# Leaving out the waits that an earlier wait of the same engine already covers, in a kernel of attention and MLP over pairs of heads

## The edit

A Python helper, run while the programs are written out, remembers for each engine and semaphore the highest count waited for so far. A wait is written out only where its count is higher than that. It is put around the waits of TensorE, VectorE and ScalarE (and of the helpers shared with other engines); only some `wait_ge` calls with a computed pair stay as they are. No data operation, order, buffer or increment changes. The core of the diff; all other places have the same form:

```diff
+        passed = {}
+
+        def fresh(eng, semaphore, count):
+
+            if count <= passed.get((id(eng), id(semaphore)), -1):
+                return False
+            passed[id(eng), id(semaphore)] = count
+            return True
+
         def wait_drained(eng, segment, b, *units):
...
             for bank, count in last.items():
-                eng.wait_ge(drained[bank], count)
+                if fresh(eng, drained[bank], count):
+                    eng.wait_ge(drained[bank], count)
...
             def fill(segment, b, unit):
...
                 if before > 0:
-                    pe.wait_ge(drained[bank], before)
+                    if fresh(pe, drained[bank], before):
+                        pe.wait_ge(drained[bank], before)
                 if attended[0] > 0:
-                    pe.wait_ge(oT_copied, attended[0])
+                    if fresh(pe, oT_copied, attended[0]):
+                        pe.wait_ge(oT_copied, attended[0])
...
             def turn(n, slots):
-                pe.wait_ge(probs_ready, n + 1)
+                if fresh(pe, probs_ready, n + 1):
+                    pe.wait_ge(probs_ready, n + 1)
                 if n > 0:
-                    pe.wait_ge(pT_copied, n)
+                    if fresh(pe, pT_copied, n):
+                        pe.wait_ge(pT_copied, n)
...
             def attend(segment, b, n, slots, ps_out):
-                pe.wait_ge(pT_copied, n + 1)
+                if fresh(pe, pT_copied, n + 1):
+                    pe.wait_ge(pT_copied, n + 1)
                 if n > 0:
-                    pe.wait_ge(oT_copied, n)
+                    if fresh(pe, oT_copied, n):
+                        pe.wait_ge(oT_copied, n)
                 if ps_out is ps_units:
                     for bank in range(BANKS):
-                        pe.wait_ge(drained[bank], in_banks[bank])
+                        if fresh(pe, drained[bank], in_banks[bank]):
+                            pe.wait_ge(drained[bank], in_banks[bank])
...
             def copy_out(n, slots, ps_out):
-                dve.wait_ge(oT_ready, n + 1)
+                if fresh(dve, oT_ready, n + 1):
+                    dve.wait_ge(oT_ready, n + 1)
```

More of the change, by code:

```diff
@@ L549, in square_low @@
             if i == 1:
-                eng.wait_ge(hid_low, FT * (B - 1))
-            else:
-                eng.wait_ge(low, count - 1)
+                if fresh(eng, hid_low, FT * (B - 1)):
+                    eng.wait_ge(hid_low, FT * (B - 1))
+            else:
+                if fresh(eng, low, count - 1):
+                    eng.wait_ge(low, count - 1)
             if i >= FT + 2:
-                eng.wait_ge(last_low[i % 2], (i - FT) // 2)
+                if fresh(eng, last_low[i % 2], (i - FT) // 2):
+                    eng.wait_ge(last_low[i % 2], (i - FT) // 2)
             eng.tensor_tensor(square, hid_relu[:, i % 2, cols], hid_relu[:, i % 2, cols],
                               ALU.mult).then_inc(squared, 1)
-            eng.wait_ge(squared, count)
-            eng.wait_ge(hid_high, FT * (b - 1) + i + 1)
+            if fresh(eng, squared, count):
+                eng.wait_ge(squared, count)
+            if fresh(eng, hid_high, FT * (b - 1) + i + 1):
+                eng.wait_ge(hid_high, FT * (b - 1) + i + 1)
             if i < FT:
@@ L572, in final @@
             sp2 = spikes(n)[:, half, :].rearrange("p (t d) -> p t d", t=2)
-            eng.wait_ge(gate_b_loaded, 16 * n + 16)
-            eng.wait_ge(y_free, 2 * n + half + 3)
+            if fresh(eng, gate_b_loaded, 16 * n + 16):
+                eng.wait_ge(gate_b_loaded, 16 * n + 16)
+            if fresh(eng, y_free, 2 * n + half + 3):
+                eng.wait_ge(y_free, 2 * n + half + 3)
             eng.tensor_tensor(sp2, sp2, gate_b[:, :].unsqueeze(1).to_broadcast([P, 2, D]),
                               ALU.mult).then_inc(out_chain, 1)
-            eng.wait_ge(out_chain, 2 * n + half + 1)
+            if fresh(eng, out_chain, 2 * n + half + 1):
+                eng.wait_ge(out_chain, 2 * n + half + 1)
             eng.tensor_tensor(sp2, sp2, x2_rows(n)[:, 2 * half:2 * half + 2, :], ALU.add).then_inc(final_ready, 1)
@@ L901, in drain @@
                 bank, before = bank_use(segment, b, unit)
-                act.wait_ge(filled[bank], before + 1)
+                if fresh(act, filled[bank], before + 1):
+                    act.wait_ge(filled[bank], before + 1)
                 return ps_unit[bank], drained[bank]
@@ L1005, in exp_step @@
                 if a == 0:
-                    act.wait_ge(min_ready, n + 1)
+                    if fresh(act, min_ready, n + 1):
+                        act.wait_ge(min_ready, n + 1)
                 if n == 0 and a == 0:
-                    act.wait_ge(low_made, 1)
-                    act.wait_ge(zeros_made, 2)
+                    if fresh(act, low_made, 1):
+                        act.wait_ge(low_made, 1)
+                    if fresh(act, zeros_made, 2):
+                        act.wait_ge(zeros_made, 2)
                 for part in range(2):
@@ L1027, in copy_pT @@
             def copy_pT(n, slots):
-                act.wait_ge(pT_ready, n + 1)
+                if fresh(act, pT_ready, n + 1):
+                    act.wait_ge(pT_ready, n + 1)
                 if n == 0:
-                    act.wait_ge(zero_rows_stored, 16)
-                    act.wait_ge(out_zeroed, 32)
-                else:
-                    act.wait_ge(oT_ready, n)
+                    if fresh(act, zero_rows_stored, 16):
+                        act.wait_ge(zero_rows_stored, 16)
+                    if fresh(act, out_zeroed, 32):
+                        act.wait_ge(out_zeroed, 32)
+                else:
+                    if fresh(act, oT_ready, n):
+                        act.wait_ge(oT_ready, n)
                 if slots[0] < LIGHT:
@@ L1136, in unit @@
                 if u == first_projected(segment):
-                    pe.wait_ge(xT_high, 2 * b + 4)
-                    pe.wait_ge(xT_low, 2 * b + 4)
+                    if fresh(pe, xT_high, 2 * b + 4):
+                        pe.wait_ge(xT_high, 2 * b + 4)
+                    if fresh(pe, xT_low, 2 * b + 4):
+                        pe.wait_ge(xT_low, 2 * b + 4)
                 if kind in ("Q", "K", "NQ", "NK"):
@@ L1169, in unit @@
                     duos = DUOS * light_batch(segment, b, u)
-                    pe.wait_ge(oT_copied, duos + (duo_of(LIGHT - T + i) + 1 if kind == "LX" else LIGHT // 2))
+                    if fresh(pe, oT_copied, duos + (duo_of(LIGHT - T + i) + 1 if kind == "LX" else LIGHT // 2)):
+                        pe.wait_ge(oT_copied, duos + (duo_of(LIGHT - T + i) + 1 if kind == "LX" else LIGHT // 2))
                     for p in range(PAIRS):
@@ L1174, in unit @@
                 elif kind in ("HO", "HX"):
-                    pe.wait_ge(oT_copied, DUOS * b if kind == "HO" else DUOS * b + duo_of(SLOTS - 1) + 1)
+                    if fresh(pe, oT_copied, DUOS * b if kind == "HO" else DUOS * b + duo_of(SLOTS - 1) + 1):
+                        pe.wait_ge(oT_copied, DUOS * b if kind == "HO" else DUOS * b + duo_of(SLOTS - 1) + 1)
                     for p in range(PAIRS):
@@ L1240, in project @@
                 if i == 0:
-                    pe.wait_ge(y_free, 2 * b)
+                    if fresh(pe, y_free, 2 * b):
+                        pe.wait_ge(y_free, 2 * b)
                 if half != 1:
-                    pe.wait_ge(hid_high, n + 1)
+                    if fresh(pe, hid_high, n + 1):
+                        pe.wait_ge(hid_high, n + 1)
                     pe.wait_ge(*low_made_of(segment, b, i))
@@ L1378, in iteration @@
                     wait_drained(pe, segment, b, *PROJECTED_AHEAD)
-            pe.wait_ge(consts_made, 6)
-            pe.wait_ge(c_loaded, 16)
+            if fresh(pe, consts_made, 6):
+                pe.wait_ge(consts_made, 6)
+            if fresh(pe, c_loaded, 16):
+                pe.wait_ge(c_loaded, 16)
             ps, full_bank = fill("setup", 0, ("SC", 0))
@@ L1419, in drain @@
                 bank, before = bank_use(segment, b, unit)
-                dve.wait_ge(filled[bank], before + 1)
+                if fresh(dve, filled[bank], before + 1):
+                    dve.wait_ge(filled[bank], before + 1)
                 return ps_unit[bank], drained[bank]
@@ L1442, in center @@
                 elif tiles.start == 0:
-                    dve.wait_ge(mod_a_loaded, 16 * n)
-                dve.wait_ge(mv1_ready, n + 1)
+                    if fresh(dve, mod_a_loaded, 16 * n):
+                        dve.wait_ge(mod_a_loaded, 16 * n)
+                if fresh(dve, mv1_ready, n + 1):
+                    dve.wait_ge(mv1_ready, n + 1)
                 for t in tiles:
@@ L1451, in modulate @@
             def modulate(n):
-                dve.wait_ge(ln_chain, 3 * n + 2)
-                dve.wait_ge(rstd1_ready, n + 1)
+                if fresh(dve, ln_chain, 3 * n + 2):
```

(60 more changed lines are left out.)

195 lines of the change are left out of this document (130 added, 65 removed).

## The program it belongs to

```python
mod = (_silu(L0_c) @ L0_wmod).reshape(L0_c.shape[0], 6, 1, -1)
sa, ca, ga, sb, cb, gb = (mod[:, 0], ..., mod[:, 5])
h = _layernorm(x) * (1 + ca) + sa
x = x + ga * attention(h)     # local windows of 3 x 64 keys, plus 256 routed queries and keys, 8 heads of 64
h = _layernorm(x) * (1 + cb) + sb
x = x + gb * mlp(h)           # square(relu(h @ W_fc.T)) @ W_proj.T, then 5 spiking steps, their mean
```

## The kernel as it stood

| what | before |
|---|---|
| median of 3 runs, us | 888.31 |
| profiled execution, us | 886.48 |
| its span, us | 884.5 |
| TensorE matmul busy, us | 778.7 (88%) |
| TensorE weight load busy, us | 631.2 (71%) |
| ScalarE busy, us | 602.6 (68%) |
| VectorE busy, us | 585.4 (66%) |
| GpSimd busy, us | 214.8 (24%) |
| instructions in the profile | 22588 |

### Its profile

How to read it: one execution, slowest core, us unless ns; L and a number is a source line. 1 busy time by engine, 2 the same in 40 slices (tenths; PEclk the granted TensorE clock), 3 DMA queues, 4 the chain that set the end, 5 groups by cost and what they waited for, 6 DMA issues and landing times.

```text
span 884.5 us, 22588 instructions
## 1 busy us (share of the span) xinstructions
PE 778.7 (88%) x8722; PEld 631.2 (71%) x8722; DVE 585.4 (66%) x1692; ACT 602.6 (68%) x1656; POOL 214.8 (24%) x274
## 2 busy tenths in 40 slices
PE   5766798899989999899989998899989998798786
PEld 2545576688767877688767877688767877677676
DVE  5687844786667755886677755785677755532655
ACT  3465666788667876788667866788667866587433
POOL 3213030213412132213412132213312132100335
PEclk8968999999999999999999999999999999989989
DMA  8410110200131002200131002200121000200100
GB/s 319 147 37 20 61 52 5 91 2 25 38 96 50 25 20 73 90 3 25 36 97 49 26 24 68 91 1 29 34 97 49 25 26 31 90 2 1 46 22 24
DMA packets 32872, 45.26 MB, mean 51 GB/s; under 512 B 3336, under 2 KB 28176, under 8 KB 32544
## 3 DMA queue, kind: packets, MB, share of 16 engines
q1 hardware_dynamic: 29648, 37.53, 12.6%
q0 software_dynamic: 2304, 6.29, 2.3%
q10 hardware_dynamic: 816, 0.00, 0.0%
HBM read 32.52 MB, written 14.97 MB: 54 GB/s over the span
## 4 chain that ended last, share of the span: by engine, by line
PE 64%; DVE 9%; ACT 8%; issue 4%; DMA 2%; POOL 1%; DVEq 0%; ACTq 0%; POOLq 0%; SPq 0%
PE ps_units L1112 26%; PE ps_y L1253 10%; PE ps_units L1172 6%; PE ps_units L1360 4%; PE ps_units L1177 3%; PE ps_scores L1300 3%; PE ps_units L1343 3%; PE ps_turned L1316 3%; ACT probs L1012 2%; DVE late L1645 2%; ACT hT L964 1%; DMA routed_out<-late,picks 1%; DMA hn<-routed_out 1%; DVE loT L1645 1%; ACT probs L1024 1%
## 5 line engine op out<-in xcount | busy, mean ns | idle before, releaser
L1012 ACT ACTIVATE probs<-ps_scores,row_min 128x192 f32<-128x192 f32 (+2 forms) x384 | 159.9, 426 | 30.7 <-DVE row_min L1624 15.6
L1024 ACT ACTIVATE probs<-probs,row_inv 128x192 f32<-128x192 f32 (+2 forms) x384 | 146.0, 455 | 39.2 <-DVE row_inv L1633 39.2
L1112 PE MATMUL ps_units<-xT,wqkv 128*128 128x512 f32 x384 | 104.5, 411 | 9.0 <-DVE loT L1645 3.4
L1253 PE MATMUL ps_y<-wprojT,hid_parts 128*128 128x256 f32 x720 | 103.3, 288 | 0.9 <-POOL hid_parts L560 0.9
L1253 PEld LDWEIGHTS ps_y<-wprojT,hid_parts 128*128 128x128 f32 x720 | 92.7, 188 | 9.0 <-issue 5.5
L1112 PE MATMUL ps_units<-h_parts,wfcT 128*128 128x512 f32 x336 | 92.1, 409 | 6.6 <-ACT hid L979 2.1
L1112 PEld LDWEIGHTS ps_units<-xT,wqkv 128*128 128x128 f32 x384 | 71.0, 192 | 29.6 <-issue 7.6
L1035 ACT ACTIVATE probsT<-ps_turned 128x768 f32<-128x768 f32 x64 | 51.6, 806 | 52.9 <-PE ps_units L1349 35.1
L1012 ACT ACTIVATION_READ_ACCUMULATOR probs<-ps_scores,row_min 128x1 f32 x384 | 77.9, 203 | 0.0
L1112 PEld LDWEIGHTS ps_units<-h_parts,wfcT 128*128 128x128 f32 x336 | 59.7, 191 | 22.0 <-issue 8.8
L1316 PEld LDWEIGHTS ps_turned<-ident,probs 64*128 64x128 f32 x1280 | 48.2, 141 | 33.6 <-issue 24.8
(11 more groups left out here) (212 smaller groups left out, 1652.4 us busy)
## 6 DMA issues: line engine op xcount, KB each, us to landing
xa<-in_L_attn_x SPq DMA_DIRECT2D x8, 512.0 KB, 4.0
normed_rows<-hn SPq DMA_DIRECT2D x8, 512.0 KB, 3.0
lx<-in_L_attn_x SPq DMA_DIRECT2D x8, 512.0 KB, 3.9
hn<-routed_out SPq DMA_DIRECT2D x7, 512.0 KB, 4.0
routed_out<-zero_rows SPq DMA_DIRECT2D x14, 256.0 KB, 4.2
out_x<-hid SPq DMA_DIRECT2D x12, 256.0 KB, 2.2
gates_ab<-mod_rows SPq DMA_DIRECT2D x16, 128.0 KB, 3.9
full<-mod_rows SPq DMA_DIRECT2D x7, 256.0 KB, 4.2
```

Source lines behind the costliest of these rows:

```text
L1012: ins = act.activation(probs[:, n % 2, a, probs_columns(s, part)], ps_scores[:, part, a * SEL + lo:a * SEL + hi], ACT.Exp, bias=row_min[:, ...
L1024: ins = act.activation(rows, rows, ACT.Identity, scale=row_inv[:, n % 2, part, a:a + 1])
L1112: ins = pe.matmul(ps, w(wi, k, w_cols), a(ai, k, a_cols), start=(n == 0), stop=(n == 3 * KD - 1))
L1253: ins = pe.matmul(ps_y[t // 2][:, (t % 2) * D:(t % 2 + 1) * D], hid_parts[hi][:, i % 2, t * P:(t + 1) * P], wprojT[wi][:, f, :], start=(f ...
```

## Timing with the edit

New time over old: 0.9916, so faster.

| what | before | after |
|---|---|---|
| median of 12 runs, us | 888.07 | 879.62 |
| profiled execution, us | 886.48 | 879.78 |
| its span, us | 884.5 | 878.0 |
| TensorE matmul busy, us | 778.7 | 782.1 |
| instructions in the profile | 22588 | 22217 |

The ratio after to before is 0.9916, 95% interval 0.9897 to 0.9936: faster by 7.5 us (5.7 to 9.1), under 1%. It is taken over the fast runs, without the one of 4058.51 us, and not from the two medians, which differ by 8.4 us. The last row is counted in the trace's records. The records of the semaphore instructions (EVENT_SEMAPHORE) name only semaphores, waited for or changed, and no tile, in all 1392 of before; 302 of the 371 instructions that went are TensorE's.

What follows compares the result with a forecast made beforehand. TensorE was taken to bound the kernel (matmuls busy 778.7 of 884.5 us, 64% of the chain). About 6 us from waits dropped at attend, less where another engine's hand-over ends the wait, gave 881 us, range 874 to 888.

Steps and rivals of the forecast that it cites:

- The term for `attend`: Between turn's last transpose and attend's first matmul: two of four waits go, half of 0.13 us, 95 times, 6 us.
- The step that failed: First fill of each bank behind an attend: losing its wait for drained, ahead of the lasting copy_out wait, gains nothing.
- The term for the projections: TensorE's idle time put down to issue ahead of the projections: 7.6 us, of which perhaps a sixth goes with the fills.
- Less where another engine's hand-over then ends the wait: Limit on the whole gain of about 6 us: smaller where another engine's hand-over then ends TensorE's wait; no size given.
- ScalarE and VectorE: Their waits that start the hand-overs (oT_ready, filled, min_ready) rise with each use and stay; no gain counted from them.
- The rival: Engines running earlier meet differently on banks or memory; chain matmuls 3% longer, 899 us; no chance of its own given.

## Review

### Why the prediction held, and which of its steps did not

The main cause: the kernel became faster, 888.07 to 879.62 us (ratio 0.9916), because at two hand-overs fewer semaphore instructions of TensorE now stand between the end of the wait that really lasts and the first weight load (673 in all before, 371 after). One is `attend` (the product of probabilities and values), which waits until the two PSUM banks of the units are drained. The other is the first `fill` of a bank behind it, which waits for `copy_out`, VectorE's reduction of what `attend` made. In before 744 weight loads have one wait and none has two; 415 semaphore instructions of TensorE have one wait and 258 have two. Behind `copy_out`, where in before the lasting wait was in a semaphore instruction, the gap from the end of the awaited work to the first matmul was 0.10 to 0.26 us (59 cases); with it on the weight load it is 0.055 (56 of 58 in after). At `attend` the 59 gaps were 0.14 to 0.36 us, and 0.05 to 0.06 in 58 of 59 with the bank filled last on the weight load. Changing only the order of the waits at these two places, with every one kept, took 877.36 against 886.5 us (ratio 0.9909). So the place of the waits is enough for the whole gain. Whether their number pays besides is open: with covered waits left out on TensorE neither in `attend` nor in the first `fill` behind it, the kernel took 883.59 against 886.42 us, a gain of 3.4 us (1.5 to 5.3), of which these gaps account for 1.6.

- The time. Forecast were 881 us with a range of 874 to 888, and within 2%; 879.62 us came. The gain of "about 6 us" was 7.5 (5.7 to 9.1). That the sum came so close is in part luck: its one large term rested on a misread gap, and a hand-over that it put at nothing was worth 3.7 us by itself.
- The term for `attend`: 95 times half of 0.13 us, 6 us, for two of its four waits. Left out in `attend` alone, the waits gave 4.8 us (3.1 to 6.6). The size held, the account of it did not. The 0.13 us of issue on the chain between `turn` (the transposes) and `attend` were taken for the time to step over four waits. Only one semaphore instruction stood there, behind the end of ScalarE's drain of the bank filled last; it stayed, and at that place nothing was gained (0.13 us again). Of the hand-overs at `attend` 59 follow a drain while TensorE idles; before they cost 0.14 to 0.36 us each, after 31 of them 0.05 to 0.06 and the other 28 still 0.14 to 0.15, because `attend` waits for bank 0 first, whichever was filled last. The sum of these gaps fell from 11.9 to 5.7 us, and to 3.2 where the waits kept their number and the bank filled last came first.
- The step that failed: that the wait for `drained` in the first `fill` behind an `attend` "stands ahead of a wait that really lasts" and so "is worth nothing on the path", and that the 0.14 us behind `copy_out` stay as latency. On the engine the order was the other way round (430.040 us for the lasting wait, 430.116 for the covered one): the covered wait rode on the weight load, and the lasting one stood ahead of it in a semaphore instruction. The 0.14 us became 0.04, and putting the wait for `copy_out` first in `fill`, with nothing left out, gave 3.7 us (2.3 to 5.1). With the waits left out everywhere on TensorE but in `attend` the gain was 5.8 us.
- The term for the projections, a sixth of the 7.6 us that TensorE idles ahead of them under the name of issue: that row was renamed. The wait for `copy_out` ahead of them was 4.9 us under its own name and 7.6 under issue, and is 13.0 us after. With `attend` left as it was, something of it does go: with the order in `fill` alone changed the wait is 9.6 us, with 0.8 under issue.
- "Less where another engine's hand-over then ends the wait" was right in kind: the gaps of the two hand-overs lost 11.7 us and the kernel 7.5; in the stretch where TensorE's granted clock is 1.00 in every trace (185 to 740 us before) 6.7 and 4.6. That the parts do not add up, 4.8 us with the waits left out in `attend` alone and 5.8 everywhere else on TensorE against 7.5 together, is not shown to be this: in that stretch they do add up, 1.6 and 3.3 against 4.6, and the rest lies where the clock differs between the traces, within what the three intervals allow. Part of what the gaps lost and the kernel did not gain can be seen: at one `copy_out`, counted to the second matmul, 0.074 us are left of the 0.092 us won at the first (0.461 to 0.387 us behind its end). TensorE's busy time went from 778.7 to 782.1 us for the same 8722 matmuls, with 51 us at the lower clock level in that trace and 48 in the one before. The rest was not traced to its waits.
- ScalarE and VectorE: they were forecast to give nothing. With covered waits left out there and on GpSimd, TensorE as before, the kernel took 887.94 against 886.5 us, ratio 1.0013 (0.9993 to 1.0034). The rival, matmuls longer by some 3% from engines that run earlier (899 us), did not come: TensorE's busy time is 0.4% longer in after.

### What to carry to other kernels

The order is the first thing to try where an instruction waits for several semaphores: here the wait written first stood on the weight load (pT_copied on 96 loads of `attend` in before, the bank filled last on 95 once it was written first), and writing the one that ends last first, at two places of the source and with nothing left out, took 8.1 us of 886.5. Leaving out the covered waits paid here where one pushed the lasting wait into an instruction of its own, on the engine that bounds the kernel: 4.8 us in `attend` alone, 5.8 everywhere else on TensorE. Left out on the other three engines, 69 semaphore instructions gave nothing (ratio 1.0013). The 0.14 us of "issue" behind `copy_out` were one such instruction and became 0.04 us by the order alone, so look at the order of the waits before pricing such a gap by their number.

### What the runs showed of the hardware

The wait for `copy_out` cost more in a semaphore instruction than on the weight load: from the end of VectorE's reduction to the first matmul 0.054 to 0.057 us with the wait on the load (56 of 58 cases in after), and in before 0.146 to 0.148 where one semaphore instruction started in the gap (34 cases) and 0.257 or 0.258 where two did (8 cases). In before, with no matmul running, semaphore instructions of TensorE next to each other start 110 or 111 ns apart, and the weight load 75 or 76 ns after the last. What the same instructions cost beside matmuls still running is not settled. The record of a semaphore instruction with two waits can hold the second of them: 52 of the 673 on TensorE before last 0.46 to 2.51 us, all others 51 ns.

The mean granted clock of TensorE goes with the scatter: of the twelve runs of after, the nine with 0.969 to 0.971 of full speed took 878.1 to 879.9 us, the three with 0.961 to 0.963 took 883.5 to 884.4 us. The two groups lie some 4.5 us apart, more than half of the 7.5 us that were to be measured.
